# A four-stage transformer block: last-stage weights loaded in twelve pieces, constant matmuls in the first attention, and one rounding pass fewer in the last stage

## The edit

The weights come in twelve pieces of 256 KB, one at each of the steps 1 to 12, behind the shift. ScalarE sums one piece in each of the steps 2 to 13, and the mean is taken at step 14 (before: 13). TensorE gets constant matmuls whose results nobody reads: sixteen ahead of the first pass 2, and two in each place of the last batch where a pass 1 would stand. In the last stage the scaling and the rounding of `h` become one pass. Its result is float32 with the rounding constant still in it; it is transposed in float32, and the copy after the transposes takes the constant off.

```diff
@@ sync @@
-                if b == 1:
-                    sp.dma_start(bit_f[:], shared["bit_dram"].rearrange("i p n -> p i n")).then_inc(s["bit_in"], 16)
                 if ready(b - 1):
                     load_out(b - 1)
                 if ready(b + 1):
                     shift(b + 1)
+                if 1 <= b <= BIT_PIECES:
+                    i, cols = (b - 1) // 4, slice((b - 1) % 4 * (FF // 2), ((b - 1) % 4 + 1) * (FF // 2))
+                    sp.dma_start(bit_f[:, i, cols], shared["bit_dram"][i, :, cols]).then_inc(bit_in[b % 2], 16)
@@ tensor @@
+            def occupy(pair, count):          # BURST, LAST_FILL = 16, 2; filler is 128 x 512, F32R, all ones
+                for _ in range(count):
+                    nc.tensor.matmul(p1[pair][:, 0:2 * D], filler[:, 0:P], filler[:], start=True, stop=True)
             for b in range(-4, B + 1):
+                if b == 0:
+                    wait(pe, s["max_done"], 14)
+                    occupy(0, BURST)
...
                     if ready(n):
                         pass1(n, unit)
+                    elif b == B - 1:
+                        wait(pe, s["max_done"], 8 * B)
+                        occupy(0, LAST_FILL)
                     if ready(b):
                         pass2(b, 4 * q + 3)
                     if ready(n):
                         pass1(n, unit + 1)
+                    elif b == B - 1:
+                        occupy(1, LAST_FILL)
@@ scalar @@
+                        if k == 13 and 2 <= b < 2 + BIT_PIECES:
+                            sum_bit_weights(b - 2)
...
-                if 3 <= b < 6:
-                    sum_bit_weights(b - 3)
@@ last stage, vector @@
-                nc.vector.tensor_scalar(hs[:], h[b.parity][:], hr[:, b.parity:b.parity + 1], col(hqs, b),
-                                        ALU.mult, ALU.mult).then_inc(s["hs_done"], 1)
-                wait(dve, s["hs_done"], b.number + 1)
                 wait(dve, s["ht_ready"], b.number - 1)
-                nc.vector.tensor_scalar(hq[b.parity][:], hs[:], ROUND, ROUND, ALU.add, ALU.subtract).then_inc(s["hq_done"], 1)
+                nc.vector.tensor_scalar(hq[b.parity][:], h[b.parity][:], col(hqs, b), ROUND,
+                                        ALU.mult, ALU.add).then_inc(s["hq_done"], 1)
@@ last stage, tensor @@
-                    last = nc.tensor.transpose(h_tr[:, c * P:(c + 1) * P], hq[b.parity][:, c * P:(c + 1) * P], ident[:])
+                    last = nc.tensor.transpose(h_tr[:, c * P:(c + 1) * P], hq[b.parity][:, c * P:(c + 1) * P], ident_f[:])
@@ last stage, scalar @@
-                nc.scalar.activation(hq_t[b.parity][:], h_tr[:], ACT.Copy).then_inc(s["ht_read"], 1)
+                nc.scalar.activation(hq_t[b.parity][:], h_tr[:], ACT.Identity, bias=magic_neg[:, 0:1]).then_inc(s["ht_read"], 1)
```

More of the change, by code:

```diff
@@ L30 @@
 N_CONSTS = 5
+BIT_PIECES = 12
+BURST, LAST_FILL = 16, 2
 STAGE_COLS = 3072
@@ L116, in attention0 @@
     bit_f = sb("bit_f", [P, 3, 2 * FF])
-    bit_sum = sb("bit_sum", [P, 3])
-    bit_abs = sb("bit_abs", [P, 2 * FF], BF16)
+    bit_sum = sb("bit_sum", [P, BIT_PIECES])
+    bit_total = sb("bit_total", [P, 3])
+    bit_abs = sb("bit_abs", [P, FF // 2], BF16)
     bit_scale = sb("bit_scale", [P, 3])
@@ L121, in attention0 @@
     ones = sb("ones", [P, P])
+    filler = sb("filler", [P, 2 * D], F32R)
     neg_dram = dram("neg_dram", (B, GROUPS, 2 * D))
@@ L134, in attention0 @@
         shift_in p2_ready exp_done v_psum vst_done pv_done out_done factor_chain factor_done
-        fin_done act_set bit_in bit_mean bit_chain bit_scaled""".split()
+        fin_done act_set bit_mean bit_chain bit_scaled""".split()
     s = {n: sem(n) for n in names}
     x_in = [sem(f"x_in{i}") for i in range(4)]
+    bit_in = [sem(f"bit_in{i}") for i in range(2)]
     dist_in = [sem(f"dist_in{i}") for i in range(SLOTS)]
@@ L323, in _ @@
                         pass1(n, unit + 1)
+                    elif b == B - 1:
+                        occupy(1, LAST_FILL)
                     if q == 0 and ready(b + 3):
                         project_qk(b + 3)
-                    elif q == 0 and b == B - 3:
-                        wait(pe, s["act_set"], 4)
-                        wait(pe, s["dve_set"], 2)
+                    elif q == 0 and b == B - 2:
+                        wait(pe, s["act_set"], 1 + BIT_PIECES)
                         wait(pe, s["vst_done"], b + 1)
-                        nc.tensor.matmul(misc[:, 0:3], ones[:], bit_sum[:], start=True, stop=True).then_inc(s["bit_mean"], 1)
+                        nc.tensor.matmul(misc[:, 0:BIT_PIECES], ones[:], bit_sum[:], start=True, stop=True).then_inc(s["bit_mean"], 1)
                     elif q == 1 and ready(b + 1):
-                        if b == B - 3:
+                        if b == B - 2:
                             wait(pe, s["bit_chain"], 1)
@@ L389, in bit_scales @@
                 dve.wait_ge(s["bit_mean"], 1)
-                nc.vector.tensor_scalar(shared["bit_mean"][:], misc[:, 0:3], 1.0 / (D * FF), Q_EPS,
+                nc.vector.tensor_reduce(bit_total[:], misc[:, 0:BIT_PIECES].rearrange("p (i k) -> p i k", i=3),
+                                        AX.X, ALU.add).then_inc(s["bit_chain"], 1)
+                dve.wait_ge(s["bit_chain"], 1)
+                nc.vector.tensor_scalar(shared["bit_mean"][:], bit_total[:], 1.0 / (D * FF), Q_EPS,
                                         ALU.mult, ALU.max).then_inc(s["bit_chain"], 1)
-                dve.wait_ge(s["bit_chain"], 1)
+                dve.wait_ge(s["bit_chain"], 2)
                 nc.vector.reciprocal(bit_scale[:], shared["bit_mean"][:]).then_inc(s["bit_chain"], 1)
@@ L406, in round_bit_weights @@
                 if i == 2:
+                    wait(dve, s["bit_chain"], 3)
                     nc.vector.tensor_scalar(w, w, bit_scale[:, i:i + 1], ROUND, ALU.mult, ALU.add).then_inc(s["bit_scaled"], 1)
@@ L410, in round_bit_weights @@
                 if i == 2:
-                    wait(dve, s["bit_chain"], 5)
+                    wait(dve, s["bit_chain"], 6)
                     nc.vector.tensor_scalar(shared["bit_w"][i][:], w, ROUND, None, ALU.subtract)
             nc.vector.memset(one_rows[:], 1.0).then_inc(s["dve_set"], 1)
+            nc.vector.memset(filler[:].bitcast(F32), 1.0)
             nc.vector.memset(ones[:], 1.0).then_inc(s["dve_set"], 1)
@@ L436, in _ @@
                         low_part(b + 3)
-                    if q == 0 and b == B - 3:
+                    if q == 0 and b == B - 2:
                         bit_scales()
@@ L475, in evacuate_max, with sum_bit_weights @@
                 nc.scalar.activation(top[:], misc[0:HEADS0, 0:D], ACT.Copy).then_inc(s["top_done"], 1)
[L477 to L481, removed]
+            def sum_bit_weights(k):
+                i, cols = k // 4, slice(k % 4 * (FF // 2), (k % 4 + 1) * (FF // 2))
+                wait(act, bit_in[(k + 1) % 2], half_of(k))
+                wait(act, s["act_set"], k + 1)
+                nc.scalar.activation(bit_abs[:], bit_f[:, i, cols], ACT.Abs,
+                                     accum_out=bit_sum[:, k:k + 1]).then_inc(s["act_set"], 1)
             def round_bit_weights(i):
                 w = bit_f[:, i, :]
-                wait(act, s["bit_chain"], 2)
+                wait(act, s["bit_chain"], 3)
                 nc.scalar.activation(w, w, ACT.Identity, scale=bit_scale[:, i:i + 1], bias=magic[:, 0:1]).then_inc(s["bit_scaled"], 1)
             def place_bit_weights(i):
-                wait(act, s["bit_chain"], 3 + i)
+                wait(act, s["bit_chain"], 4 + i)
                 nc.scalar.activation(shared["bit_w"][i][:], bit_f[:, i, :], ACT.Identity, bias=magic[:, 1:2])
@@ L1654, in bitlinear @@
     hqs = sb("hqs", [P, B])
-    hq = [sb(f"hq{i}", [P, FF], BF16) for i in range(2)]
+    hq = [sb(f"hq{i}", [P, FF]) for i in range(2)]
+    down_unit = sb("down_unit", [P, 1])
+    magic_neg = sb("magic_neg", [P, 1])
     hq_t = [sb(f"hq_t{i}", [P, FF], BF16) for i in range(2)]
@@ L1659, in bitlinear @@
     u_ps = ps("u", FF)
-    h_tr = ps("h_tr", FF, BF16)
+    h_tr = ps("h_tr", FF)
     x_tr = ps("x_tr", 2 * P, BF16)
@@ L1666, in bitlinear @@
     names = """set_done aggr sqrt_done x_chain square_done xq_done xq_steps rq_done w_chain xt_ready xt_read
-        g_ready u_ready silu_done h_done sq_done max_done ms_done pow_done h_chain hs_done hq_done
+        g_ready u_ready silu_done h_done sq_done max_done ms_done pow_done h_chain hq_done
         ht_ready ht_read y_ready x_done stored""".split()
@@ L1727, in step @@
                     transpose_h(b.plus(-1))
-            pe.wait_ge(s["set_done"], 5)
+            pe.wait_ge(s["set_done"], 7)
             transpose_x(fixed(0))
@@ L1751, in _ @@
             nc.vector.tensor_copy(ident[:], ident_f[:]).then_inc(s["set_done"], 1)
+            nc.vector.memset(magic_neg[:, 0:1], -ROUND).then_inc(s["set_done"], 1)
```

(19 more changed lines are left out.)

## The program it belongs to

```python
x = x + tanh(g_xattn[0]) * L0_xattn(layernorm(x), ctx)
x = x + tanh(g_ffn[0])   * L0_moe(layernorm(x))
x = x + tanh(g_xattn[1]) * L1_xattn(layernorm(x), ctx)
x = x + tanh(g_ffn[1])   * L1_ffn(layernorm(x))

def act_quant(x):                       # in L1_ffn; x is first divided by its rms
    scale = 127 / clip(max|x| over a row, 1e-5)
    return round(clip(x * scale, -128, 127)) / scale
def weight_quant(w):
    scale = 1 / clip(mean|w|, 1e-5)
    return round(clip(w * scale, -1, 1)) / scale
# L1_ffn: bitlinear(silu(bitlinear(x, w_gate)) * bitlinear(x, w_up), w_down), F = 1024
```

## The kernel as it stood

| what | value |
|---|---|
| measured, median of 3 | 1265.77 us |
| profiled execution | 1275.43 us, span 1273.5 us |
| TensorE / VectorE / ScalarE / GpSimd busy | 87% / 65% / 45% / 21% |
| mean granted TensorE clock of the span (1.00 is full) | 0.918 |
| granted clock 90 to 160 us | 0.50 |
| granted clock 160 to 165, 165 to 170, 170 to 180 us | 0.89, 1.00, 0.83 |
| granted clock 180 to 290, 290 to 300, 300 to 330 us | 1.00, 0.71, 0.50 |
| first pass 2 starts, last evacuation of the attention ends | 46.94 us, 311.59 us |
| VectorE busy in the last stage, 1200 to 1260 us | 8.92 to 9.54 of each 10 us |

### Its profile

One profiled execution on the slowest core, in us unless ns is written; L12 is line 12 of the kernel. 1 busy time (PEld: TensorE's weight loads), 2 busy tenths in 40 slices (PEclk: granted clock), 3 DMA queues, 4 the chain that ended last, 5 costly groups with the idle time before them and its releaser, 6 DMA issues. The chain is left out here.

```text
span 1273.5 us, 20363 instructions
## 1 busy us (share of the span) xinstructions
PE 1113.4 (87%) x6718; PEld 801.4 (63%) x6718; DVE 830.7 (65%) x1481; ACT 571.3 (45%) x1004; POOL 264.0 (21%) x383
## 2 busy tenths in 40 slices
PE   2879999996489999999999469999999999995675
PEld 1545556653266676667676358888888888873343
DVE  6755578871465555445544467777887778775996
ACT  0244577776244223222222444445454454443664
POOL 3101112110000000000000134333433344332761
PEclk9985599996689999999999689999999999998987
DMA  4342123221221100000000300000000000000000
GB/s 137 123 152 76 57 89 117 93 76 41 89 87 50 50 2 1 0 0 0 1 1 0 108 25 5 10 5 4 4 4 8 4 4 4 0 1 1 14 25 29
DMA packets 40256, 47.62 MB, mean 37 GB/s; under 512 B 8401, under 2 KB 34082, under 8 KB 39778
## 3 DMA queue, kind: packets, MB, share of 16 engines
q1 hardware_dynamic: 40194, 46.82, 11.3%
HBM read 27.21 MB, written 6.68 MB: 27 GB/s over the span
## 5 line engine op out<-in xcount | busy, mean ns | idle before, releaser
L364 DVE TENSOR_REDUCE a_mx<-a_p 128x4 f32<-128x1024 f32 x128 | 151.5, 1220 | 57.5 <-PE a_p L265 57.5
L464 ACT ACTIVATE a_probs<-a_p 128x512 f32<-128x512 f32 x256 | 140.1, 595 | 87.5 <-PE a_p L287 85.8
L1578 POOL TENSOR_SCALAR c_ms<-c_ssq 128x4 f32<-128x4 f32 x80 | 16.3, 204 | 614.9 <-DVE c_ssq L1329 614.9
L894 DVE TENSOR_TENSOR m_sg<-m_sg,m_u 128x512 f32<-128x512 f32 x68 | 46.8, 688 | 147.2 <-PE m_u L703 139.4
L993 ACT ACTIVATE m_sg<-m_g 128x512 f32<-128x512 f32 x68 | 40.7, 598 | 215.2 <-PE m_g L703 215.1
L287 PE MATMUL a_p<-a_stack 32*128 32x256 f32 x512 | 103.5, 384 | 19.0 <-DMA a_stack<-a_top 9.9
L287 PEld LDWEIGHTS a_p<-a_stack 32*128 32x128 f32 x512 | 69.6, 226 | 72.0 <-ACT a_probs L464 40.1
L1170 PE MATMUL c_pj<-c_w_hi,c_in_hi 128*128 128x512 f32 x192 | 85.2, 444 | 11.5 <-DVE c_w_lo L1312 7.5
L1475 ACT ACTIVATE c_sq<-c_pj 128x512 f32<-128x512 f32 x80 | 47.8, 597 | 101.2 <-PE c_pj L1172 101.2
L300 PE MATMUL a_pv<-a_probs,a_vst 128*32 128x256 f32 x1024 | 88.1, 473 | 1.2 <-ACT a_probs L464 1.2
L1242 PE MATMUL c_out<-c_w_hi,c_o_hi 128*128 128x256 f32 x256 | 86.2, 337 | 1.7 <-DVE c_o_lo L1367 1.7
(11 more groups left out here) (241 smaller groups left out, 2692.4 us busy)
## 6 DMA issues: line engine op xcount, KB each, us to landing
a_stack<-a_split SPq DMA_DIRECT2D x48, 256.0 KB
stage<-in_mix_w_dram SPq DMA_DIRECT2D x17, 384.0 KB, 3.0
stage<-in_att_w_dram SPq DMA_DIRECT2D x10, 512.0 KB, 4.3
a_out_dram<-a_heads_out SPq DMA_DIRECT2D x16, 256.0 KB, 2.3
a_bit_f<-in_bit_w_dram SPq DMA_DIRECT2D x1, 3072.0 KB, 11.5
x<-in_x_dram SPq DMA_DIRECT2D x4, 512.0 KB, 4.0
a_ctx<-in_ctx_dram SPq DMA_DIRECT2D x4, 512.0 KB, 5.2
a_val<-a_out_dram SPq DMA_DIRECT2D x16, 128.0 KB, 2.8
```

What stands on the lines that cost most here:

```text
L364: nc.vector.tensor_reduce(out, p1[pair][:].rearrange("p (i c s) -> p i c s", i=2, c=2), AX.X, ALU.max, negate=True).then_inc(s["max_done"], 1)
L464: nc.scalar.activation(probs[g % 2][:, j, :, :].rearrange("p c t -> p (c t)"), p2[k % 2][:], ACT.Exp).then_inc(s["exp_done"], 1)
```

## A guess before measuring

TensorE was taken to set the pace in the first attention and VectorE, busy about 94% of the time, in the last stage. Gains of 35 and 7 us summed to 42, giving 1224 us, within 1206 to 1244.

## Timing with the edit

Change in run time: -2.9%.

The changed kernel takes 1228.42 us (median; 1223.32 to 1233.11) against 1265.95 us before. The ratio is 0.9713, with a 95% interval of 0.9678 to 0.9748. The profiled execution took 1233.59 us, its span 1231.8 us.

The account below looks back on a forecast made before the run.

Parts of the forecast that it names:

- The load: First attention: in twelve pieces behind the shift, it removes a wait of about 7 us; 27 more if the clock stays up.
- The twelve sums: First attention, on ScalarE: a cost of some 0.7 us each, of which 4 us were let reach TensorE.
- The burst: First attention: sixteen matmuls delay the first softmax by about 6 us and lift the clock some 20 us earlier, worth about 8.
- The fill: End of the first attention: keeps the last three quarters of the last batch from half clock, about 3 us.
- The last stage: Last stage: one VectorE pass of 850 ns goes, 11 us over 16 tiles, against slower float32 transposes; counted as 7 us.

## Looking back

### Why the time was forecast well and its main cause was not

**The main cause is the short sums on ScalarE.** Put alone into the kernel before, with the 3 MB load left in place, and with it the wait of 7.29 us for the small transfer of the row maxima behind it (the shift), the twelve short sums brought the time to 1241.89 us, a ratio of 0.982 (0.9771 to 0.987): 23 of the 36 us that the whole change gains by the ratios. All four of its times (1240.76 to 1251.5 us) lie below all thirteen of the kernel before that were taken beside them (1259.96 to 1278.2 us).

The short sums don't act by less waiting: in the attention, pass 2 waits 8.9 us in all for the exponentials before, and 9.8 us with the short sums. The gain goes with TensorE's clock. Its mean over the whole execution was 0.939 to 0.946 in those four runs, and 0.913 to 0.935 in the thirteen. By the medians that is some 49 us less at half clock (twice the missing share of the clock, times the span). At 7.1 matmuls per us at half clock and 11 at full clock these are worth 17 us, an estimate.

The table has the granted clock of the profiled executions; "first sum" is the start of the first sum in that execution.

| kernel | sums | clock, 100 to 240 us | clock, first sum to 240 us |
|---|---|---|---|
| before | three long | 0.77 | 0.85 |
| before, load moved behind the shift | three long | 0.90 | 0.90 |
| before, sixteen constant matmuls ahead of the first pass 2 alone | three long | 0.83 | 0.81 |
| before, 32 constant matmuls near 86 us | three long | 0.98 | 0.97 |
| before, short sums alone | twelve short | 1.00 | 1.00 |
| before, pieces (load and short sums) | twelve short | 1.00 | 1.00 |
| the change, and it without load pieces, burst, fill or new last stage, each in turn | twelve short | 1.00 in all five | 1.00 in all five |

The last column is the one to go by. In the kernel before the clock had been at half for 45 us, since the wait for the shift, when the first long sum began, so that stretch isn't the sums' doing. Where the short sums stood together with that wait (in two kernels) the clock was back after 10 us, 9 and 7 us before the first short sum. The kernel with the 32 constant matmuls kept a high clock and was not fast, 1260.94 us: its 8.93 us of constant matmuls followed an idle time of 10.00 us.

A long sum holds ScalarE for 1.91 us, the next exponential comes late, and TensorE waits 0.88 us. The kernel before, ScalarE and TensorE in the timeline, the first of the three sums and the last:

```profile
131.59 1.91 ACT L480 ACTIVATE a_bit_abs<-a_bit_f 128x2048 bf16<-128x2048 f32 x1
...
169.69 1.91 ACT L480 ACTIVATE a_bit_abs<-a_bit_f 128x2048 bf16<-128x2048 f32 x1
...
172.23 0.38 PE L287 MATMUL a_p<-a_stack 32*128 32x256 f32 x1 [0.88 <-ACT a_probs L464]
```

Its windows behind the last, with the granted clock third from the end of the line:

```profile
172.00:174.00 2.00, 1.77 (x15) 1.40 (x16) 1.19 (x3) 2.00 (x5) 0.00 (x0) 1.00 0.21 66
174.00:176.00 2.00, 2.00 (x19) 0.99 (x21) 1.76 (x4) 1.57 (x5) 1.31 (x2) 0.68 0.40 135
176.00:178.00 2.00, 2.00 (x25) 0.96 (x16) 0.52 (x2) 0.71 (x2) 1.35 (x2) 0.50 0.20 65
```

In the four traces with long sums eight of them began at full clock. Each was followed by a wait of 0.88 us, and six by a fall within 6 us of their start. A short sum takes 0.63 us, and TensorE then waits 0.46 us at a place where it waits 0.30 us in a step without a sum; ScalarE and TensorE in the changed kernel:

```profile
160.81 0.63 ACT L503 ACTIVATE a_bit_abs<-a_bit_f 128x512 bf16<-128x512 f32 x1
...
162.16 0.89 PE L293 MATMUL a_p<-a_stack 32*128 32x256 f32 x4 [0.46 <-ACT a_probs L486]
```

None of the seven traces with short sums has a fall between 100 and 240 us.

Point by point:

- *The time.* 1224 us was forecast, within 1206 to 1244; 1228.42 was measured. That the sum held is luck: the load was put 25 to 29 us too high and the sums 27 us too low, and the two offset each other.
- *The load, 34 us: out of the shift's way it was to save the wait (7) and to turn 75 us at half clock behind it into 48 at full clock (27).* This is the step that failed. The half clock did begin behind the wait, and I gave the wait the whole of it. With the load alone moved behind the shift the kernel took 1255.81 us, a ratio of 0.9964 (0.9921 to 1.0007); with the whole load alone put back into the changed kernel it took 1234.86 us, 7 us lost. The load is worth 5 to 9 us, about its own wait of 7.03 us. The wait began the stretch and did not set its length: behind the same wait, with short sums, half clock lasted 10 us. And the 75 us were read from one execution, a long one (1275.43 us).
- *The twelve sums as a cost of 4 us.* Wrong in sign: they are the 23 us. The group of three sums of 1912 ns was in the profile, off the path by its busy time (5.7 us in all), and I priced only what the new sums add, not what the old ones did to the engine that waits.
- *The burst, sixteen constant matmuls ahead of the first pass 2, a gain of 2 us net.* Alone in the kernel before it gave 1262.05 us, a ratio of 0.9944 (0.9905 to 0.9983), 7 us; beside the pieces nothing can be seen (0.9727 without it, 0.9713 with it).
- *The fill, constant matmuls in the last batch, 3 us by keeping the clock up there.* Nothing: 1228.07 us and 0.9725 without it. At full clock it makes a quarter of the last batch 3.71 us, at half clock 6.34, against 4.55 without it at half clock.
- *The last stage, 7 us.* The mechanism was right and the size near: 9 us by the ratios (0.9783 with the old stage, 0.9713 with the new one), 11.3 between the two traces. VectorE was the limit there, and one pass of 807 ns did the work of two of 850 and 737 ns. The float32 transposes took 0.31 us a tile more, less than the 0.5 allowed.

Short sums (23), load (9 beside them, 0.982 to 0.975) and last stage (9) make 41 us where 36 were measured; burst and fill add nothing to them, and the intervals are each some 4 to 10 us to a side.

Open are four things. The short sums are both shorter and placed elsewhere in the step, and these two were not separated. The stretches at half clock behind the first sum, 7 to 47 us in the four traces with long sums, would cost 2.5 to 17 us at the rates above, 10 us on average; the traces so account for less than half of the 23 us, the mean clocks for some 17. Why the clock stayed at half from 87 to 131 us in the kernel before, ahead of any sum, no trace says. And the wait itself, filled with work, was not tried in a form that filled it.

### What to carry to other kernels

Where TensorE is busy nearly all the time, look at what other engines slip in between its inputs: a rare long instruction on the engine that feeds it may cost many times its length through the clock, and cutting it into short ones can pay though their sum is longer (three of 1.91 us against twelve of 0.63 us and their reads, for a gain of 23 us). What starts a stretch at half clock need not be what keeps it, and the trace's nearest wait is only a candidate for the first; put each part of a change alone into the old kernel before giving it the whole stretch. In the two traces of the last batch that could be compared, constant matmuls kept the clock where they began before it fell, and where they began behind the fall they were paid at half speed.

### What the runs showed of the hardware

- The clock fell behind waits of TensorE far below the 7.03 us one: 0.88 us behind a sum, with TensorE busy 1.77 of 2.00 us just ahead of the fall. At full clock six of eight waits of 0.88 us were followed by a fall, and all five of 1.14 to 1.81 us for a shift (between 60 and 70 us, in five kernels). The 75 waits of 0.44 to 0.48 us between 100 and 240 us in the seven traces with short sums were not.
- Being busy didn't bring it back at once. In the kernel before TensorE was busy 9.67 to 10.00 of each 10 us from 110 to 160 us at 0.50. The Trainium skill ("TensorE: Matmul & The Clock Gate", section "What's actually happening") says that the slow state is the default and that activity releases it. The trace agrees for the burst: behind its sixteen matmuls of 512 columns (6.80 us) the first four matmuls of pass 2 took 0.50 us, against 0.80 us without it. It does not agree for this stretch of busy 32-row and 32-column matmuls.
- Several of the rises in the attention came within 4 us of the start of a projection, whose matmuls use the full array: near 72 and 161 us in the kernel before, near 72 and 96 us with the load put back. (The first is read from the matmuls' durations; the clock's column shows 1.00 up to the first fall.) Not every projection brought one (93 us in the kernel before did not).
- The same instructions of the attention gave half clock from 56 to 60 us in one trace and from 67 to 92 us in another that differed only in the last stage. A single trace of a clock is one draw.
